# Attention logits of the target nodes: placed by TensorE instead of scattered through DRAM

## The diff under test

The scatters of the target logits into a DRAM array, the array's load and its clearing at the start are gone. In their place the wave gets two more stages for each chunk, at_start on DVE and to_start on PE. For each tile, DVE makes a 128x128 matrix that marks the partition in which each node's edges start, and a 128x416 matrix that holds the node's logit at the column of its first edge; PE multiplies the two and adds up over the 25 tiles in one PSUM bank. The scan that spreads the logits over a node's columns then reads that bank. Five such pairs of matrices are held at a time. In the attention stages the product of a node's own row by its weight moves from one DVE operation for a chunk to one ACT operation for each tile.

```diff
-                           + [("gT0", "A"), ("gh0", "A")])
-PHASES["gat0"] = [("gtop0", "V"), ("gexp0", "A"), ("gmix0", "V"), ("gT1", "A"), ("gh1", "A")]
+                           + [("gT0", "A"), ("gh0", "A"), ("at_start0", "V"), ("to_start0", "P")])
+PHASES["gat0"] = [("gtop0", "V"), ("gexp0", "A"), ("gmix0", "V"), ("gT1", "A"), ("gh1", "A"),
+                  ("at_start1", "V"), ("to_start1", "P")]
 PHASES["gat1"] = [("gtop1", "V"), ("gexp1", "A"), ("gmix1", "V")]
-UNFILLED = ("std", "norm", "tanh", "state", "gtop", "gmix", "gexp", "stats", "bn")
+UNFILLED = ("std", "norm", "tanh", "state", "gtop", "gmix", "gexp", "stats", "bn", "start")
...
+STARTS = 5
...
+        ad_e = sb("ad_e", [P, L])
+        steps = sb("steps", [P, L])
...
+        def start_tile(t):
+
+            at = t % STARTS * (P + L)
+            return FM[6][:, at:at + P], FM[6][:, at + P:at + P + L]
...
-                sp.wait_ge(ad_scattered, 16 * NT * (l + 1))
-                sp.dma_start(ad_e[:].rearrange("p l o -> p (l o)"), ad_g).then_inc(ad_in, 16)
...
-                if l:
-                    pool.wait_ge(ad_in, 16 * l)
-                for c in range(NC):
-                    pool.wait_ge(*done(f"gh{l}", c))
-                    for t in tiles(c):
-                        scatter(ad_at_start[:, :], start_i[:, t:t + 1], adN[:, t, :]).then_inc(ad_scattered, 16)
...
-            act.dma_start(ad_g, zeros).then_inc(zeros_out, 16)
...
+                    for x in t:
+                        nc.scalar.activation(yN[:, x, 0:D], yN[:, x, 0:D], ACT.Copy, scale=gap3[:, x, 2:3])
...
+            def at_start(l):
+
+
+                def go(c):
+                    v.wait_ge(*done(f"gh{l}", c))
+                    for t in tiles(c):
+                        if l * NT + t >= STARTS:
+                            v.wait_ge(start_placed, l * NT + t - STARTS + 1)
+                        row, column = start_tile(t)
+                        v.tensor_scalar(row, steps[:, 0:P], edge_row[:, t:t + 1], None, ALU.is_equal)
+                        ins = v.tensor_scalar(column, steps[:], count[:, t:t + 1], adN[:, t, 0:1], ALU.is_equal, ALU.mult)
+                    return ins
+                return go
...
+            link(v.tensor_copy(steps[:], FM[6][:, 0:L]))
...
+            link(v.tensor_scalar(tmp[:], count[:], float(L), None, ALU.is_equal))
+            link(v.tensor_tensor(edge_row[:], edge_row[:], tmp[:], ALU.add))
+            link(v.scalar_tensor_tensor(count[:], tmp[:], float(-L), count[:], ALU.mult, ALU.add))
+            link(v.scalar_tensor_tensor(count[:], count[:], 1.0, has[:], ALU.add, ALU.mult))
+            link(v.tensor_scalar(count[:], count[:], -1.0, None, ALU.add))
...
                 split_table(k, gN)
+                v.wait_ge(start_placed, NT * (l + 1))
                 make_unit(k, 0)
 
-                v.wait_ge(ad_in, 16 * (l + 1))
                 v.wait_ge(ad_row_in, 16 * (l + 1))
-                link(v.tensor_tensor_scan(ad_e[:, :, 0], same[:], ad_e[:, :, 0], ad_row[:, l, 0:1], ALU.mult, ALU.add))
+                link(v.tensor_tensor_scan(ad_e[:], same[:], ps[:, 7, 0:L], ad_row[:, l, 0:1], ALU.mult, ALU.add))
                 make_unit(k, 1)
...
-                    link(v.tensor_tensor(y, y, wide(gap3[:, t, 2]), ALU.mult))
...
+                    k = names.index(name)
+                    if k and (is_filled(name) or WHO[name] == "P"):
+                        pe.wait_ge(*done(names[k - 1], c))
+                    if WHO[name] == "P":
+                        work[name](c)
+                    elif is_filled(name):
                         work[name](c).then_inc(filled, 1)
...
+            def to_start(c):
+
+                for t in tiles(c):
+                    row, column = start_tile(t)
+                    pe.matmul(ps[:, 7, 0:L], row, column, start=(t == 0), stop=(t == NT - 1)).then_inc(start_placed, 1)
```

More of the change, by code:

```diff
@@ L78 @@
         FILLED_AT[_name, _c] = _count["P"]
-    _count[WHO[_name]] += 1
-    DONE_AT[_name, _c] = _count[WHO[_name]]
+    if WHO[_name] != "P":
+        _count[WHO[_name]] += 1
+        DONE_AT[_name, _c] = _count[WHO[_name]]
 class Pass:
@@ L198, in build @@
         q_at_start = dram("q_at_start", (EP, D))
-        ad_at_start = dram("ad_at_start", (EP, 2))
         sums = dram("sums", (EP + 1, D))
@@ L216, in build @@
         running_max = sb("running_max", [P, L + 1])
-        ad_e = sb("ad_e", [P, L, 2])
+        ad_e = sb("ad_e", [P, L])
+        steps = sb("steps", [P, L])
         xN = sb("xN", [P, NT, D])
@@ L345, in build @@
         dst_i = gN.rearrange("p t d -> p (t d)")[:, 2 * L:3 * L - 14].bitcast(I32)
-        dst_tail = ad_e[:].rearrange("p l o -> p (l o)")[:, 0:14].bitcast(I32)
+        dst_tail = ad_e[:, 0:14].bitcast(I32)
         ps = ctx.enter_context(nc.psum_tensor("ps", [P, 8, 512], F32))
@@ L381, in build @@
         q_scattered, q_row_in = sem("q_scattered"), sem("q_row_in")
-        adtab_out, ad_scattered = sem("adtab_out"), sem("ad_scattered")
-        ad_row_in, ad_in = sem("ad_row_in"), sem("ad_in")
+        adtab_out, ad_row_in, start_placed = sem("adtab_out"), sem("ad_row_in"), sem("start_placed")
         maxima_ready, maxima_turned = sem("maxima_ready"), sem("maxima_turned")
@@ L436, in build @@
         q_g = q_at_start.rearrange("(p l) d -> p (l d)", p=P)
-        ad_g = ad_at_start.rearrange("(p l) d -> p (l d)", p=P)
         wih, whh = (a[f"L2_gnn_gru_W{n}"].rearrange("l k n -> k l n") for n in ("ih", "hh"))
@@ L734, in _ @@
             gather_pass(0)
-            pool.wait_ge(zeros_out, 16 * (NG + 3))
+            pool.wait_ge(zeros_out, 16 * (NG + 2))
             pool.wait_ge(prep_done, 1)
@@ L1154, in attend_trip @@
                     v.wait_ge(gathered[s], 16 * GATHERED[k * NG + g])
-                    link(v.tensor_tensor(alpha[:], rows[:, :, 0], ad_e[:, c, 0], ALU.add))
+                    link(v.tensor_tensor(alpha[:], rows[:, :, 0], ad_e[:, c], ALU.add))
                     link(leaky(both[:, 1], alpha[:]))
@@ L1404, in state @@
                     return v.tensor_tensor(h, h, x, ALU.add)
-                run_wave(f"gru{l}", {f"cell{l}": cell, f"state{l}": state, f"pq{l + 1}": message_table(l + 1),
+                run_wave(f"gru{l}", {f"cell{l}": cell, f"state{l}": state, f"pq{l + 1}": message_table(l + 1), "at_start0": at_start(0),
                                      "l2_back": back("l2_back"), "l2_norm": norm("l2", xN)})
@@ L1472, in attend @@
                     return spread(c)
-                run_wave(f"gat{l}", {f"gtop{l}": node_maxima, f"gmix{l}": attend})
+                run_wave(f"gat{l}", {f"gtop{l}": node_maxima, f"gmix{l}": attend, "at_start1": at_start(1)})
             v.sem_inc(spread_ready, 1)
@@ L1696, in _ @@
                         "ro1": product([(ro1[D:P], STATE)], W), "l2_back": node_product(FM[2][0:W], ro2[:], D),
-                        "gT0": turn(xN), "gh0": node_product(FM[0][0:D], gwx[:, 0, :], WX)}
+                        "gT0": turn(xN), "gh0": node_product(FM[0][0:D], gwx[:, 0, :], WX), "to_start0": to_start}
                 if l < NLAYER - 1:
@@ L1715, in _ @@
                 mm.then_inc(carried, 1)
-                run_wave(f"gat{l}", {"gT1": turn(yN), "gh1": node_product(FM[0][0:D], gwx[:, 1, :], WX)})
+                run_wave(f"gat{l}", {"gT1": turn(yN), "gh1": node_product(FM[0][0:D], gwx[:, 1, :], WX),
+                                     "to_start1": to_start})
 _LAID_OUT = ("x", "src", "dst", "edge_attr_16")
```

## What the kernel has to compute

```python
def _gat_layer(x, src, dst, n_nodes, W, a_src, a_dst, b):
    h = x @ W
    alpha_s = h @ a_src
    alpha_d = h @ a_dst
    e = leaky_relu(alpha_s[src] + alpha_d[dst], 0.2)
    m = segment_max(e, dst, num_segments=n_nodes)
    w = exp(e - m[dst])
    z = segment_sum(w, dst, num_segments=n_nodes)
    alpha = w / (z[dst] + 1e-16)
    out = segment_sum(alpha[:, None] * h[src], dst, num_segments=n_nodes)
    return out + b
```

## Baseline

| | |
|---|---|
| time, median of 3 | 3148.66 us (3147.81 to 3150.0) |
| the profiled execution's own time | 3150.42 us |
| its span | 3148.3 us |
| PE busy | 2591.5 us (82%) |
| DVE busy | 2291.5 us (73%) |
| POOL busy | 2238.1 us (71%) |
| ACT busy | 1510.4 us (48%) |
| mean granted TensorE clock | 0.893 of full |

### Profiler output for the unedited kernel

One profiled execution on the slowest core, in us unless ns is written; L12 is line 12 of the kernel. 1 busy time (PEld: TensorE's weight loads), 2 busy tenths in 40 slices (PEclk: granted clock), 3 DMA queues, 4 the chain that ended last, 5 costly groups with the idle time before them and its releaser, 6 DMA issues. The chain is left out here.

```text
span 3148.3 us, 72955 instructions
## 1 busy us (share of the span) xinstructions
PE 2591.5 (82%) x27587; PEld 2368.0 (75%) x27587; DVE 2291.5 (73%) x6950; ACT 1510.4 (48%) x2670; POOL 2238.1 (71%) x2227
## 2 busy tenths in 40 slices
PE   6899758999398999579999579996789994699971
PEld 6799637999267999549999369996479994599871
DVE  5898736876325999857999559999458875578776
ACT  3655321111037777357887268884524443244442
POOL 5677746777637777677777677777477776777774
PEclk9899858999688999779999789998789996699985
DMA  5888817998317999649999379996178883588861
GB/s 172 320 325 289 255 39 251 370 339 290 110 30 270 339 337 338 197 132 310 340 341 319 85 242 337 340 339 219 31 226 270 279 259 111 145 262 272 257 192 41
DMA packets 331283, 757.12 MB, mean 240 GB/s; under 512 B 114547, under 2 KB 163389, under 8 KB 284252
## 3 DMA queue, kind: packets, MB, share of 16 engines
q1 hardware_dynamic: 252408, 669.39, 60.0%
q0 software_dynamic: 70912, 71.66, 11.0%
q10 hardware_dynamic: 7780, 14.10, 1.2%
HBM read 559.21 MB, written 195.71 MB: 240 GB/s over the span
## 5 line engine op out<-in xcount | busy, mean ns | idle before, releaser
L1587 PE MATMUL ps<-big 128*128 128x192 bf16 (+1 forms) x22854 | 2067.8, 248 | 0.4 <-issue 0.3
L692 POOL DMA_INDIRECT ringG<-tab,src_i x1638 | 1634.4, 998 | 538.2 <-issue 488.9
L1587 PEld LDWEIGHTS ps<-big 128*128 128x128 bf16 x22854 | 1927.4, 98 | 61.4 <-issue 15.4
L1063 DVE SCALAR_TENSOR_TENSOR ringG<-ringG,same 128x64 f32<-128x64 f32 x2075 | 585.2, 282 | 145.8 <-DMA ringG<-tab,src_i 77.8
L777 ACT COPY big<-ps 128x384 f32<-128x384 f32 (+1 forms) x468 | 187.1, 455 | 387.6 <-PE ps L1587 387.0
L692 POOL DMA_INDIRECT ringG<-in_x,src_i x273 | 286.9, 1051 | 116.3 <-issue 82.3
L1063 DVE SCALAR_TENSOR_TENSOR edge_side<-edge_side,same 128x64 f32<-128x64 f32 x1245 | 348.6, 280 | 10.1
L804 ACT ACTIVATE big<-big,ones 128x1408 bf16<-128x1408 bf16 x234 | 333.9, 1458 | 2.5
L1173 DVE SCALAR_TENSOR_TENSOR ringG<-ringG,expo 128x65 f32<-128x65 f32 x830 | 239.8, 289 | 100.5 <-ACT ringG L823 22.1
L1032 DVE TENSOR_SCALAR big<-big,node_f 128x1408 bf16<-128x1408 int16 x441 | 257.8, 610 | 73.6 <-PE ps L1587 39.7
L1032 DVE TENSOR_SCALAR big<-src_hot_b,node_f 128x1408 bf16<-128x1408 int16 x430 | 251.4, 610 | 38.7 <-PE ps L1587 32.5
(11 more groups left out here) (276 smaller groups left out, 2217.8 us busy)
## 6 DMA issues: line engine op xcount, KB each, us to landing
big<-kept SPq DMA_DIRECT2D x234, 1056.0 KB
big<-kept SPq DMA_DIRECT2D x78, 1408.0 KB
sums<-ringG SPq DMA_DIRECT2D x260, 256.0 KB
kept<-big SPq DMA_DIRECT2D x39, 1056.0 KB
edge_side<-q_at_start SPq DMA_DIRECT2D x156, 256.0 KB
sums_w<-ringG SPq DMA_DIRECT2D x104, 264.0 KB
ringG<-tab,src_i POOLq DMA_INDIRECT x1638
edge_side<-ef_mix SPq DMA_DIRECT2D x117, 160.0 KB
```

What stands on the lines that cost most here:

```text
L692: return pool.indirect_dma_start(out=out_ap, out_offset=None, in_=table, in_offset=bass.IndirectOffsetOnAxis(ap=index, axis=0))
L1063: return v.scalar_tensor_tensor(now, before if u == 0 else source[:, (u - 1) * D:u * D], same[:, c:c + 1], now, ALU.mult, ALU.add)
L1587: mm = pe.matmul(ps[:, b, 0:256 + n] if wide else ps[:, b, to:to + n], hot[t][:, u * P:(u + 1) * P], opener[:, 0:256 + n] if wide else spl ...
```

## Expected

Both attention passes were taken to end on POOL's gathers, until PE and DVE bound them. From 3148.7 us, 26 saved by earlier gathers and 13 given back by the waves made about 3136 us, range 3124 to 3147.

## Timing with the edit

Run time stayed within half a per cent, down by 0.19%.

The kernel after takes 3141.29 us (median; 3135.44 to 3146.75) beside 3147.72 us for the kernel before on the same chip, a ratio of 0.9981 with a 95% interval of 0.9974 to 0.9987: 6.0 us or 0.19% faster. The prediction had 3136, a gain of 12.7 us. The profiled execution took 3138.06 us.

What follows compares the result with a forecast made beforehand.

Steps and rivals of the forecast that it cites:

- the gain on POOL's queue: Both attention passes: without the 25 scatters POOL's first gathers start 13 and 16 us sooner, counted as 26 us in sum.
- the short allowance: Start of both attention passes: some 4 us from the table's last store to POOL's first gathers, for landing and one single gather.
- the cap by PE and DVE: Both attention passes: PE and DVE bound the pass after an estimated 13 us gain, cutting the second start's 16 to 13.
- a fixed point: End of pass 5: about 21 us of DVE work remain behind ACT's eviction of PE's last bank, leaving an estimated 13 us.
- the delay of the table: Both waves: the new stages on PE and DVE delay the node table 6 to 7 us in each, 13 together.
- DVE's price: New matrices in the waves: about 0.6 us of DVE a tile (0.41 plus an estimated 0.2), 2.4 us a chunk.
- PE's price: New products in the waves: about 0.5 us of PE a tile, 2.1 us a chunk.
- The strongest way to the other side: Waves held up by DVE, PE and five buffers waiting on each other, 15 us each, about 3153 us; slower had 0.07.
- The own row on ACT: Attention stages: saves DVE 0.4 us a chunk, perhaps 1 us at the end, returned by new preparations in pass 0.

## Review

### Why the prediction was right in direction and half off in size

**The main cause of the outcome.** Removing the 25 scatters ahead of each attention pass frees POOL: its first gather of rows follows the node table's last store by 5.5 and 5.7 us and not by 16.6 and 20.2. With the scatters gone and nothing put in their place the kernel took 3119.2 us, 27 us less than before. But the table itself comes later, because DVE's matrices and PE's products stand in the same fixed order as the work that makes it: the first wave grew from 20.85 to 30.41 us, the second from 35.24 to 44.42. Both passes end on POOL, so a start that is later by so much ends later by so much, and about 21 of the 27 us are given back. What is left is 6.0 us.

**Right in sum, in part by luck: the gain on POOL's queue.** The forecast allowed some 4 us from the table's last store to POOL's first gather of rows, for the landing and the single gather between them. Measured are 5.5 and 5.7 us: 4.2 and 4.5 until POOL goes on, and 1.25 for the single gather. So the starts gained 11.1 and 14.5 us, some 1.5 us less each than 4 us would have given. The forecast had 13 and 16, cut the second to 13 by a cap, and so had 26 in sum; the 25.6 measured fit it because the short allowance and the cap, which did not come, cancel.

**Not reached: the cap by PE and DVE.** The forecast let no pass gain over 13 us, because PE and DVE would bound it from there. It took ACT's eviction of PE's last bank, with DVE's work behind it, as a fixed point. The traces show that it moves with POOL: this eviction ends 322 and 323 us behind POOL's first gather in the two passes of the kernel before, 324 and 324 in the kernel after, 324 and 322 with neither scatters nor placing, and DVE starts its last group 29.6 to 31.4 us behind that eviction in all six. What ties PE to POOL there was not tested. Without the scatters and the placing POOL's gathers took 351.3 and 350.8 us from first to last (351.1 and 350.0 before), so the cap did not bite at starts that came 10.2 and 14.2 us sooner.

**Mis-sized: the wave.** The step that failed is the delay of the table, 6 to 7 us in each wave, worked out from PE at about 0.5 us a tile and DVE at about 0.6. Measured are 9.6 and 9.2, so 18.7 us and not 13. DVE's price held: its pairs of matrices start 0.60 us apart. What did not hold is PE's price, and the way from the price of a chunk to the delay of the table:

- PE's price. The half microsecond was the mean of one record, and an f32 product of this shape leaves two: 42.4 us of busy time for 50 products are 0.85 us a tile. The row that the price was taken from had shown as much: 22.4 us in 50 records for 25 products, 0.90 us each.
- PE's order. The first chunk's products stand ahead of the third chunk's table, so the third chunk's logits wait for that whole group. In the first wave the gap between the second and third copy of logits grew from 4.50 to 9.85 us, which is 5.35 of the 9.6; the later chunks come 4.4 to 4.6 us apart where they came 3.6 apart.
- DVE's wait, handed on to PE. In the second wave the same gap grew from 6.26 to 14.01 us, 7.75 of the 9.2. There DVE's order has the first chunk's matrices behind the maxima of the fifth chunk, which wait 4.59 us for POOL's gathers of its sums. PE therefore stands idle for 6.72 us ahead of the first new products, which then take 5.26 us, and only behind them makes the third chunk's table, for which ACT had the input ready at 2686.9 us, three microseconds before that wait of DVE's ended. The forecast counted how long the new work keeps an engine and not what it waits for. No run changes the order, so what this wait costs by itself is not shown; with the products left out PE still waited 6.82 us at the same place.
- PE's clock, which cost and gave back. In the wave before, the granted clock is 0.50, the 1.2 GHz level, and the first group of new products runs at it: 5.68 us in the first wave and 5.26 in the second, where later groups take about 3.0, so 2.7 and 2.3 us more. From there to the end of both waves the granted clock is 1.00, the 2.4 GHz level, which shortens a chunk's table products from 1.97 to 1.10 us and its turn from 1.06 to 0.63. No run held the clock at one level with all else the same, so what it is worth on balance stays open. The Trainium skill, "TensorE: Matmul & The Clock Gate", Part 1 (The HAM clock gate), has 1.2 GHz as the default level and 2.4 GHz for a busy array; by that rule the first products of a wave cost twice the later ones, and the trace agrees (5.68 and 2.96 us). But with PE multiplying 52 of the 416 columns the level stayed at 1.2 GHz although the profile has PE busy for 26.50 of 27.00 us, and why is not shown.

**Which engine holds the wave.** In the first it is PE, busy for 30.99 of 31.00 us; with the products left out and DVE's matrices kept, that wave fell to 22.12 us. In the second it is DVE first: its matrices alone, without products, keep the wave at 41.75 us (6.5 of the 9.2 us), since PE waits for them ahead of a chunk's table. Thinning one engine's share therefore brought little. Making 52 of the 416 columns on DVE took 1.8 us off the second wave and 0.2 off the first; the operation's record still took 304 of 494 ns, that is 0.52 ns a column on 0.28 us that don't depend on the columns, both worked out from these two rows. The Trainium skill, "VectorE: DVE Perf Modes", section on the TRN2 errata, states a fixed cost per instruction for VectorE operations that read SBUF; the runs agree that the records hold a fixed part, though 0.17 us of a tile's two records overlap with their neighbours (0.28 and 0.49 us, a pair every 0.60). Multiplying 52 of the 416 columns on PE gave about 5 us (ratio 0.9966, 0.9955 to 0.9978, against 0.9981): the clock stayed at 0.50 in both waves, and the table's products at 1.97 us.

**The strongest way to the other side** was 15 us in each wave, with PE, DVE and the five buffers waiting on each other. That didn't come: DVE's waits for a free buffer come to 1.2 us in all. With the scatters put back beside the placing the kernel took 3143.4 us, ratio 0.9995, though its waves were 9 us longer: the placing is paid for only where POOL has nothing else to do meanwhile.

**The own row on ACT.** Forecast as 1 us at the end, returned elsewhere. From PE's last turn of the maxima to the end it is 49.80 us and was 51.90, and 49.81 with this part of the change alone; by the time of that kernel, 0.9998 (0.9988 to 1.0008), 2 us can't be shown.

**Open.** The two waves (+18.7 us), the gathers' starts (-25.6) and the last stage (-2.1) sum to -8.9, the profiles show -7.0 from the first wave on. The most of the 1.9 us between lies among the gathers of the second attention pass (351.61 us from first to last, before 350.01). It was not followed, being as small as the spread between the kernels. No run keeps PE's products without DVE's matrices, and none puts the new stages behind the table's in the order.

### What to carry to other kernels

When a queue is freed, ask at once what it will wait for next, and price the new work by the stage and the in-order queue that produce that input: the gain is the distance to the next waiter, not the work removed. A new stage in a fixed order also hands its own waits to the stage behind it, so look at what stands ahead of it on every engine that it uses. Divide an engine's busy time by the operations of the program and not by the records of the trace, count from start to start where records overlap, and price PE's first products of a stage at the clock that the stage had before. Where two engines fill the same stretch, thinning one leaves the time with the other: leaving both out gave 21 us, leaving out PE's products alone 9, thinning them about 5, and thinning DVE's matrices nothing clear of the noise.

### What the runs showed of the hardware

- DVE's records overlap: 0.28 us for 128 columns and 0.48 for 416, one behind the other, came round every 0.60 us.
- A POOL gather or scatter of 128 rows mostly takes 0.94 to 0.98 us with 0.30 between two, so 25 scatters of 8 bytes a row are over 30 us of its queue, though they move 25 KB.
